# Third attention phase: VectorE takes in the arriving group ahead of the logits; and changes at the heads of phases

### What does this kernel compute?

```python
x = x + _L0_xattn_ref(ctx_2048, _layernorm(x), ...)   # 8 heads
x = x + _L0_ffn_ref(_layernorm(x), ...)               # top 1 of 8 experts
x = x + _L1_xattn_ref(_layernorm(x), ctx_2048, ...)   # 16 heads of 64, a null key
x = x + _L1_ffn_ref(_layernorm(x), ...)               # top 2 of 8, and a shared expert
x = x + _L2_xattn_ref(_layernorm(x), ctx_2048, ...)   # no scores: scan, mix of patches, one projection
x = x + _L2_ffn_ref(_layernorm(x), ...)               # top 2 of 8
x = x + _L3_xattn_ref(_layernorm(x), ctx_2048, ...)   # 16 heads of 8
x = x + _L3_ffn_ref(_layernorm(x), ...)               # top 1 of 8, times its probability
return x
```

### What was edited?

1. In `l2d`, VectorE's iteration does `arrive(g + 2)` and `row_scale(g - 1)` ahead of `logits_out(g - 2)`.
2. In `l1a` and `l3a`, GpSimd asks for two tiles of answers instead of six before its first `rstd_out`, and one more tile with each step; the distance grows to what it was during the first tiles. In `l1a` the memset of `zeros` goes behind that.
3. In `l1a`, the keys of tile 0 are projected first, before the first transposes.
4. The first four loads of `xs` at the end of `l0a`, `l2d` and `l3a` are split between the queues of SyncE and ScalarE. (`l1a` keeps all four on SyncE.)
5. In `l0f`, VectorE takes in the context for the patches one tile at a time instead of four at once.

```diff
-            dispatch.first_slots(sp)
+            dispatch.first_slots(sp, range(GT // 2))
...
+            dispatch.first_slots(act_eng, range(GT // 2, GT), nc.scalar)
...
+    def gather_up_to(self, pool, i):
+        while self.asked < min(i, TILES):
+            self.gather(pool, self.asked)
+            self.asked += 1
+
+    def first_gathers(self, pool, tiles):
+
+        self.gather_up_to(pool, self.GATHERED_AHEAD)
+        for i in range(tiles):
+            self.rstd_out(pool, i)
+            self.gather_up_to(pool, i + self.GATHERED_AHEAD + 1)
+
+    def next_gathers(self, pool, i, step):
+
+        self.gather_up_to(pool, i + min(self.GATHERED_AHEAD + 1 + max(0, step), Y_BUFS + 1))
...
-                if patches and i % GT == 2 and i // GT < GROUPS:
-                    patches.take_in(dve, i // GT)
+                if patches and 2 <= i < 2 + TILES:
+                    patches.take_in(dve, i - 2)
...
+            project_k(0, 0)
+            project_k(0, 1)
             for j in range(-3, TILES + 1):
...
-            nc.gpsimd.memset(zeros[:, :], 0.0).then_inc(core.zeros_ready, 1)
...
-            for i in range(Y_BUFS):
-                arrivals.gather(pool, i)
-            for i in range(AHEAD1 - 3):
-                arrivals.rstd_out(pool, i)
-                arrivals.gather(pool, i + Y_BUFS)
+            arrivals.first_gathers(pool, AHEAD1 - 3)
+            nc.gpsimd.memset(zeros[:, :], 0.0).then_inc(core.zeros_ready, 1)
...
                 if 1 <= g <= GROUPS:
                     update(g - 1)
-                if g >= 2:
-                    dispatch.logits_out(dve, g - 2)
                 if first_here <= g + 2 < GROUPS:
                     arrive(g + 2)
                 if 1 <= g <= GROUPS:
                     row_scale(g - 1)
+                if g >= 2:
+                    dispatch.logits_out(dve, g - 2)
                 if g - 2 in unit_ended_by:
                     dispatch.route(dve, unit_ended_by[g - 2])
```

More of the change, by code:

```diff
@@ L156, in is_group, with load_slots @@
     return isinstance(g, int) and g in which
-def load_slots(core, sp, k):
+def load_slots(core, queue, k, engine=None):
     s, t = k // GT, k % GT
-    row = core.nc.sync.value_load(core.slot_rows[0:1, k:k + 1], min_val=0, max_val=NE * REGION - P)
-    sp.dma_start(core.xs[:, s % core.slot_bufs, t, :], core.table[bass.ds(row, P), :])\
+    row = (engine or core.nc.sync).value_load(core.slot_rows[0:1, k:k + 1], min_val=0, max_val=NE * REGION - P)
+    queue.dma_start(core.xs[:, s % core.slot_bufs, t, :], core.table[bass.ds(row, P), :])\
         .then_inc(core.slots_in[s % core.slot_bufs], 16)
@@ L398, in owners, with first_slots @@
             .then_inc(self.done["owners"], 1)
-    def first_slots(self, sp):
+    def first_slots(self, queue, tiles=range(GT), engine=None):
         core = self.core
-        sp.wait_ge(self.done["owners"], self.at["owners"] + 1)
+        queue.wait_ge(self.done["owners"], self.at["owners"] + 1)
         for b in range(ROW_BUFS):
-            sp.wait_ge(core.scattered[b], core.scattered_before[b])
-        for t in range(GT):
-            load_slots(core, sp, t)
+            queue.wait_ge(core.scattered[b], core.scattered_before[b])
+        for t in tiles:
+            load_slots(core, queue, t, engine)
     FIRST_LATE, LAST_WINDOW = TILES - 1, TILES + 4
@@ L493 @@
 class Arrivals:
+    GATHERED_AHEAD = 2
     def __init__(self, core, cfg, sb):
@@ L502, in __init__ @@
         self.steps = 1 if cfg is None else cfg.top + 1
+        self.asked = 0
         if cfg is None:
@@ L1712, in turning_fills @@
                   ("keys", j + 2, 0), ("keys", j + 2, 1), ("query", j + 2, 0), ("query", j + 2, 1), ("x", j + 3, 0)]
-    fills = [fill for fill in fills if 0 <= fill[1] < TILES]
+    first = [("keys", 0, 0), ("keys", 0, 1)]
+    fills = first + [fill for fill in fills if 0 <= fill[1] < TILES and fill not in first]
     return {fill: n for n, fill in enumerate(fills)}
@@ L1904, in _ @@
                     project_v(j + 1, 1)
-                if tile(j + 2):
+                if tile(j + 2) and j + 2 > 0:
                     project_k(j + 2, 0)
                     project_k(j + 2, 1)
+                if tile(j + 2):
                     project_q(j + 2, 0)
@@ L1960, in _ @@
             act_eng.wait_ge(done["cleared"], at["cleared"] + 1)
+            kt_out(0, 0)
+            kt_out(0, 1)
             for j in range(-3, TILES + 1):
@@ L2002, in _ @@
                     arrivals.rstd_out(pool, j + AHEAD1)
-                if tile(j + AHEAD1 + Y_BUFS):
-                    arrivals.gather(pool, j + AHEAD1 + Y_BUFS)
+                arrivals.next_gathers(pool, j + AHEAD1, j)
                 if tile(j - 1):
@@ L2200, in load, with take_in @@
             .then_inc(self.core.ctx_in[g % 2], 16)
[L2202 to L2212, removed]
+    def take_in(self, dve, i):
+        V, g, t = self.core.nc.vector, i // GT, i % GT
+        b = g % 2
+        if t == 0:
+            dve.wait_ge(self.core.ctx_in[b], (g // 2 + 1) * 16)
+            dve.wait_ge(self.done["patched"], self.at["patched"] + g - 1)
+        V.bn_stats(self.stats[:, b, t, :], self.ctx[:, b, t, :]).then_inc(self.done["ctx_stats"], 1)
+        dve.wait_ge(self.done["ctx_stats"], self.at["ctx_stats"] + i + 1)
+        ins = V.bn_aggr(self.mv[:, b, t, :], self.stats[:, b, t, :])
+        if t == GT - 1:
+            ins.then_inc(self.done["ctx_measured"], 1)
     def make(self, pool, g):
@@ L2250, in ends_phase @@
         values = self.core.depool_signals.values
-        values["ctx_stats"] += GROUPS
+        values["ctx_stats"] += TILES
         values["ctx_measured"] += GROUPS
@@ L2825, in _ @@
             updated = done["updated"], at["updated"]
[L2826 to L2830, removed]
+            arrivals.first_gathers(pool, AHEAD3 - 4)
             pool.wait_ge(core.slots_cleared, (NE + LAST_CLEAR) * 16)
@@ L2834, in _ @@
                     arrivals.rstd_out(pool, j + AHEAD3)
-                if tile(j + AHEAD3 + Y_BUFS):
-                    arrivals.gather(pool, j + AHEAD3 + Y_BUFS)
+                arrivals.next_gathers(pool, j + AHEAD3, j)
                 if tile(j - 1):
```

### What does the profiler show before the change?

The page is one execution under the profiler, slowest core; times in us unless marked ns, Lnnn a source line. Parts: engine busy times, 40 slices in busy tenths (PEclk is TensorE's granted clock), DMA queues, the critical chain, the costliest instruction groups (busy, mean ns, idle before and its releaser), DMA issues. The chain is left out here.

```text
span 1628.2 us, 47951 instructions
## 1 busy us (share of the span) xinstructions
PE 1361.6 (84%) x16834; PEld 1136.8 (70%) x16834; DVE 1070.1 (66%) x3211; ACT 754.0 (46%) x2053; POOL 668.9 (41%) x917
## 2 busy tenths in 40 slices
PE   5999589699999999999669995650995699999666
PEld 4878389677777877877549964540995477777566
DVE  5888566266767677667547746661654799898544
ACT  3655254344444344444216635320442588888333
POOL 2465536512322442432540055765002554743526
PEclk9999699899999999999789998755998799999779
DMA  9950144254434410000013315211332211211142
GB/s 336 379 185 16 34 118 122 68 202 178 170 137 166 191 56 14 23 25 2 22 43 94 111 53 176 68 48 47 89 93 71 89 41 38 63 36 36 48 123 70
DMA packets 130777, 157.96 MB, mean 97 GB/s; under 512 B 24543, under 2 KB 114658, under 8 KB 125040
## 3 DMA queue, kind: packets, MB, share of 16 engines
q1 hardware_dynamic: 114928, 126.23, 23.1%
q0 software_dynamic: 13024, 27.46, 5.5%
q10 hardware_dynamic: 2592, 1.20, 0.3%
HBM read 70.64 MB, written 84.63 MB: 95 GB/s over the span
## 5 line engine op out<-in xcount | busy, mean ns | idle before, releaser
L252 POOL DMA_INDIRECT slots<-carried,dest x160 | 156.7, 979 | 61.0 <-issue 44.8
L1848 PEld LDWEIGHTS l1a_t_ps<-l1a_ctx,s_l1a_w_k 128*128 128x128 f32 x1024 | 118.3, 194 | 25.2 <-issue 25.2
L1848 PE MATMUL l1a_t_ps<-l1a_ctx,s_l1a_w_k 128*128 128x128 f32 x1024 | 124.3, 280 | 0.0
L517 POOL DMA_INDIRECT l3a_y_back<-answers,back x64 | 64.2, 1003 | 135.6 <-DMA answers<-y_sb 119.6
L1838 PE MATMUL l1a_vo_ps<-s_l1a_w_v,l1a_ctx 128*64 128x512 f32 x512 | 116.9, 598 | 0.0
L1947 ACT ACTIVATE l1a_kt<-l1a_t_ps,s_l1a_null_k 128x512 f32<-128x512 f32 x64 | 44.0, 687 | 129.2 <-PE l1a_t_ps L1848 129.2
L2782 ACT ACTIVATE l3a_probs<-l3a_s_ps,l3a_least 128x128 f32<-128x128 f32 x384 | 102.3, 406 | 1.9 <-DVE l3a_least L2856 1.9
L242 POOL TENSOR_SCALAR carried<-carried,mean_var,rstd 128x128 f32<-128x128 f32 x96 | 84.0, 882 | 5.2
L2674 PEld LDWEIGHTS l3a_t_ps<-ident,l3a_probs 128*128 128x128 f32 x512 | 60.8, 149 | 35.7 <-issue 21.0
L2775 ACT ACTIVATE l3a_pt<-l3a_t_ps 128x512 f32<-128x512 f32 x128 | 71.2, 607 | 27.7 <-PE l3a_t_ps L2674 26.9
L2856 DVE TENSOR_REDUCE l3a_least<-l3a_s_ps 128x8 f32<-128x1024 f32 x64 | 74.7, 1210 | 8.3 <-PE l3a_s_ps L2687 8.2
(11 more groups left out here) (468 smaller groups left out, 3818.2 us busy)
## 6 DMA issues: line engine op xcount, KB each, us to landing
last_slots<-l1a_zeros SPq DMA_DIRECT2D x33, 1064.0 KB
slots<-l0a_zeros SPq DMA_DIRECT2D x8, 2112.0 KB
xs<-slots SPq DMA_DIRECT2D x181, 64.0 KB, 1.9
answers<-y_sb SPq DMA_DIRECT2D x43, 256.0 KB, 2.4
xs<-last_slots SPq DMA_DIRECT2D x39, 133.0 KB, 2.2
l0a_ctx<-in_ctx_t SPq DMA_DIRECT2D x32, 128.0 KB, 6.0
l0f_patch_ctx<-in_ctx_tok SPq DMA_DIRECT2D x8, 512.0 KB, 4.6
l1a_ctx<-in_ctx_t SPq DMA_DIRECT2D x32, 128.0 KB
```

The costliest lines, as they stand in the source:

```text
L252: core.nc.gpsimd.indirect_dma_start(core.table[:, :], bass.IndirectOffsetOnAxis(ap=core.dest[:, k, i:i + 1], axis=0), self.sent_rows[:, i, ...
L517: core.nc.gpsimd.indirect_dma_start(self.y_back[:, i % Y_BUFS, k, :], None, core.answers[0:self.cfg.tiles * P, :], bass.IndirectOffsetOnAx ...
L1848: mm = mmul(bank_of("keys", i, half)[:, c * P:(c + 1) * P], io["w_k"][:, part, col:col + P], ctx_sb[:, i % SLOTS, part, :], start=(part == ...
```

### What were the times without the change?

| what | before |
|---|---|
| device time, median of 3 runs | 1628.86 us (1628.05 to 1633.04) |
| time of the profiled execution | 1630.0 us |
| its span in the trace | 1628.2 us |
| mean granted TensorE clock | 0.908 |
| busy share PE, DVE, ACT, POOL | 84%, 66%, 46%, 41% |
| POOL scatters `slots<-carried,dest` | 160, 156.7 us busy |

### What was predicted before the run?

TensorE was taken to bound most phases, so gains come where it stands still: phase heads and the third attention phase, whose end GpSimd's scatters set. 7.7 + 8.5 + 7 + 5.5 is 28.7 us: 1600 us, range 1592 to 1612.

### Faster or slower?

Change in run time: -1.2%.

The changed kernel takes 1610.96 us (median of 4 runs, 1608.12 to 1615.72), against 1629.59 us for the kernel before in 4 runs beside it (1628.05 to 1633.04). The ratio is 0.9882, with a 95% interval of 0.9859 to 0.9906, so 15 to 23 us are saved. The forecast was 1600 us: 28.7 us of saving were forecast and 18.6 came. The sign and the three large terms held; two of the smaller ones did not.

The account below looks back on a forecast made before the run.

Parts of the forecast that it names:

- The sign: Whole kernel: faster by over 0.3% with chance 0.95, within 0.3% 0.03, slower 0.02.
- the three large terms: Savings forecast in the third attention phase, 7.7 us, and at the heads of the fourth, 8.5, and the second, 7.
- two of the smaller ones: First loads at three phase ends, 5.5 us saved; patches one tile at a time in the first expert phase, nothing.
- Third attention phase: Arrival ahead of the logits fills GpSimd's waits of 2.52 and 5.24 us; the phase's end moves by about 7.7 us.
- Head of the fourth attention phase: Eight of twelve gathers leave the path to the first 1/std: 10 us, less about 1.5 us of alternation, 8.5 us.
- Head of the second attention phase: Keys run while the answers are fetched; the first scores come about 7 us earlier.
- First loads: Two queues save about 2 us at each of three phase ends, the engines' meeting also being earlier: 5.5 us.
- the meeting of the engines there is also earlier: Step of the first-loads term: at three phase ends the engines also meet earlier; the term is 5.5 us.
- Patches one tile at a time: In the first expert phase, counted as nothing because that phase is bound by TensorE.
- way to the other side: Later patches delay double-buffered loads, VectorE holds eight groups, ScalarE-queue loads delay phase ends; at 4 us each about 1634 us.
- Bound by TensorE: Claim that TensorE bounds the first expert phase, given beside counting one tile of patches at a time as nothing.

### Why was the prediction right or wrong?

The change saved 18.6 us (1629.59 to 1610.96), mainly because GpSimd's stream was released sooner at three places: the first 1/std of the fourth attention phase stood behind twelve gathers and now behind four, which took 9.0 us off that phase's head (with six tiles asked for ahead put back there alone, all 9.0 came back at the head, and 5.5 in the whole kernel); the scatters of the third attention phase lost their holes, 7.0 us; and at the head of the second, the shorter row of gathers and the keys computed meanwhile took off 6.4 us. The first loads of the expert phases, split between two queues, brought 2.0, and the patches taken in one tile at a time took about 2 back.

- **Third attention phase, forecast 7.7: right, 7.0 measured.** VectorE stood for the logits of an old group while new answers had landed, and GpSimd's scatters, which set the phase's end, waited for VectorE. With the arrival first, GpSimd goes on with 0.30 us between instructions, and the way from the phase's first gather to the next phase's first transpose fell from 147.26 us to a median of 140.26. With the old order put back alone, VectorE's wait (5.22 us) and a hole of 4.96 us were there again, and the way took 145.87.
- **Head of the fourth attention phase, forecast 8.5: right, 9.0 measured** (26.79 to 17.75 us from the first gather to the first scores). What isn't settled is whether some comes back: in the rest of that phase, five profiles with two tiles ahead took 274.48 to 277.56 us at a granted clock of 0.93 to 0.94, and two with six ahead 272.25 and 274.76 at 0.95.
- **Head of the second attention phase, forecast 7: right, about 6.4 measured.** The median way from the first gather to the first scores is 11.08 us (16.98 before), and the entry is some 0.5 us shorter (0.4 to 1.25 in six profiles; a memset of 1.87 us no longer stands ahead of the first gather). With the keys put back behind the transposes alone it was 14.61: about 3.5 us of it are the keys, 2.4 the gathers.
- **First loads, forecast 5.5 over three phase ends: wrong, 2.0 at one.** Splitting the loads between two queues was to save about 2 us at each of three ends. The step that failed is "the meeting of the engines there is also earlier". The engines meet when the last of them is done, and at two of the three ends that is GpSimd, whose queue has to drain behind its scatters: at the end of the third attention phase the drain ended 1127.0 us into the run, and SyncE had issued its loads 5.0 us earlier. With all loads on one queue again those two ends took the same 9.09 and 8.43 us, and only the first took 7.74 instead of 5.74. The profile before had this in it: there the drains ended at 1135.8 and 1556.3 us, and SyncE was done at 1133.5 and 1554.4. I had looked at the pace of the loads, and not at who came last to the meeting. The lines of the profile before, at the ends of the third and the fourth attention phase (length in ns, then the start in us):

```profile
L2267 POOLq DRAIN  x1: 23664/23664/23664, 1112.1 to 1112.1; - x1
L2267 SPq DRAIN  x1: 123/123/123, 1133.5 to 1133.5; - x1
...
L2594 POOLq DRAIN  x1: 11271/11271/11271, 1545.0 to 1545.0; - x1
L2594 SPq DRAIN  x1: 123/123/123, 1554.4 to 1554.4; - x1
```

- **Patches one tile at a time, counted as nothing: wrong, about 2 us slower in the first expert phase.** The forecast's way to the other side had the late patches, but at 32 us (4 us in each of eight groups), and by another path: VectorE waiting for the loads of the context. VectorE did wait for these, 3.4 us in all in the changed kernel, and never with four tiles at once. Yet TensorE stood no longer for VectorE's rows than before (7.6 against 8.9 us). What reached TensorE came through SyncE's queue. A group's patches are finished three tiles later; the queue, which is in order, waited 34.3 us for finished patches, with four tiles at once put back 12.1, and the loads of slots stood behind that wait: the first of them began 25.9 us after the phase's first projection instead of 20.0. "Bound by TensorE" was no defence, since TensorE itself then waited 2.5 us for late slots (1.3 to 3.2 in five profiles), and never with four tiles at once. The first expert phase took 96.61 to 97.96 us with one tile at a time, 94.31 and 95.10 with four. With four put back, the way up to the next phase's first gather was even 3.2 to 3.8 us shorter.

By stretches the sum is 9.0 + 7.0 + 6.4 + 2.0 - 1.8, or 22.6 us, where 28.7 were forecast: the loads missed by 3.5, the patches by 1.8, and the three large terms by 0.8 together. That is inside the measured 15 to 23 us. The other 4 us down to 18.6 aren't assigned to a part. The stretch up to the last scatter of the first phase, which is the same code in all kernels, took from 191.81 to 200.35 us in seven profiles, 4.56 longer in the profiled pair. Without that stretch the profiled pair is 22.8 us apart, close to the sum; that the stretch is longer because of the change isn't shown. And the rest of the fourth attention phase may give some back. The range of 1592 to 1612 us held the time by 1.0 us at its slow end.

### What carries over to other kernels?

Before a load at the end of a phase is made faster, look up which engine's queue ends last at the meeting, its drain included: at two of three ends here GpSimd's came 3.9 to 5.0 us after the queues that had been sped up. An in-order stream that fetches far ahead makes its own first result late; a short distance that grows in the first steps took 9.0 us off a head here. A producer that is made finer-grained but finishes later is not free where its store stands in an in-order queue ahead of the loads that the busiest engine needs.

### What did the runs show of the hardware?

**GpSimd's memset held VectorE up.** The memset of zeros now falls into the ramp of the second attention phase. Timeline of the kernel after:

```profile
319.84 1.89 POOL L2022 MEMSET l1a_zeros<- 128x2128 f32 x1
319.94 1.87 DVE L2041 TENSOR_SCALAR l1a_xn<-carried,mean_var,rstd 128x128 f32<-128x128 f32 x1
...
322.69 0.35 DVE L2041 TENSOR_SCALAR l1a_xn<-carried,mean_var,rstd 128x128 f32<-128x128 f32 x1 [0.31 <-POOL rstd L568]
```

A scaling that takes 0.35 us alone took 1.87 us when it began 0.10 us behind a memset of 1.89 us, and ended 0.08 us behind it (1.83 to 2.04 us in four more profiles). In the run with the keys put back it began 0.14 us before the memset's end, and took 0.33 us. The first scores did not wait for it: they waited for ScalarE's queries. The Trainium skill, page "SBUF — State Buffer", section "SBUF: two separate sides", says that GpSimd and some of VectorE's operations share a pair of ports as an exclusive lock, which whichever starts first keeps for its whole instruction. By that rule a scaling that starts behind the memset ends just after it; the trace agrees (321.73 and 321.81 us). On who starts first the records are not as clear: in one of the four more profiles the scaling is recorded 0.06 us ahead of the memset, and was held for 2.04 us all the same.

**The drain of GpSimd's queue.** It ended 8.6 and 7.9 us after the last scatter of the third and fourth attention phases, and 2.7 us after that of the first, although each was followed by the same kind of meeting. Why the first is shorter was not tried.

**The keys moved ahead ran at a lower clock.** The same 32 matmuls of the keys, at the head of the second attention phase and one tile later, in the view by windows of the kernel after:

```profile
312.70:319.20 6.50, 6.49 (x33) 6.32 (x33) 2.03 (x8) 0.70 (x2) 3.99 (x7) 0.57 0.22 63
327.50:331.40 3.90, 3.90 (x36) 3.89 (x35) 3.80 (x9) 0.86 (x4) 1.88 (x3) 1.00 0.70 223
```

They took 6.44 us at a granted clock of 0.57, which is near the lower of the two levels, 1.2 of 2.4 GHz, after TensorE had stood still for 5.56 us; and 3.84 us at 1.00. In the kernel before, the 32 at the head took 5.26 us at 0.70.
